# Titans attention with an FP4 feed-forward on eight cores: another order of work for the last token tiles

## Chip, cores and metric

One Trainium2 chip, eight cores. The time is device microseconds of the slowest core, median over runs. Each core runs the same program on its own part; nothing is exchanged between cores. The profile shows one execution.

## What is computed

`L0_attn_seq` is (4, 1024, 256). Attention with a test-time memory (two linear layers per head, updated chunk by chunk by gradient, momentum and decay, then read by queries), a residual and a layer norm; then a feed-forward whose inputs, weights and hidden values go through a blockwise FP4 grid, again a residual and a layer norm.

```python
def fp4_quant_dequant(x):                      # blocks of 16 along the last dim
    scale = maximum(max(abs(xb)) / 6.0, 1e-12)
    idx = searchsorted(_MID, abs(xb / scale))
    return _GRID[idx] * sign(xb) * scale
...
ss = _rmsnorm(seq, store_norm_g)
keys, values = split(ss @ w_kv)                # 8 heads of 128, chunks of 64
grads = vmap(grad(chunk_loss))(...)            # pred = silu(k @ w0) @ w1
momentum = _assoc_scan(mom_gate, -grads)
updates = _assoc_scan(1.0 - decay, momentum)
x = q @ (mem_w0 + updates[0])
vals = silu(x) @ (mem_w1 + updates[1])
vals = _rmsnorm(vals) * (mh_gamma + 1.0) * sigmoid(sr @ w_gate)
out = vals @ w_combine
...
x = _layernorm(x + attn(x))
gate, y = fp4(x) @ fp4(w_gate).T, fp4(x) @ fp4(w_up).T
x = _layernorm(x + fp4(silu(gate) * y) @ fp4(w_down).T)
```

## The kernel before

Each core owns 4 tiles of 128 tokens (half a sequence). Per tile the memory steps run for two groups of four heads; `RLAST` is the retrieval of the last tile's second group. The feed-forward of a tile `j` (0 to 3) works on hidden halves `s`: half 0 has 384 columns, half 1 has 320. In this text 1.0 means tile 1, half 0.

There are five engines, each with one queue that is worked off in the order written; semaphores join them. Nothing sorts the work at run time: the order in the tail is written by hand, engine by engine, and that order is what the change edits. The tail, from the end of the last memory update to the output, is this:

- TensorE (block `tensor`): `hidden_half(j, s, part)` (L1410) multiplies a tile's quantised tokens with the up (part 1) or gate (part 0) weights. `retrieve_vT(RLAST)` (L1290) transposes the normalised retrieved values; `combine(RLAST)` (L1382) multiplies them with `w_combine`; this result gives tile 3 its tokens. `turn(("end", 3))` (L1339) transposes tile 3's quantised tokens. `down_transposes(j, s)` (L1579) and `down(j, s)` (L1588) transpose the quantised hidden values and multiply them with the down weights.
- ScalarE (block `scalar`): `silu_gate` (L715) and `ups_out` (L722) take the two halves out of PSUM, `square_hidden` (L616) and `square_tokens` (L611) are the square inside the quantisation, `retrieve_vT` (L630) copies the turned values out, `turn` (L597) the turned tokens, `h_transposed(j, s)` (L730, and L733 for the last 64 columns) the turned hidden values.
- VectorE (block `vector`): `hidden(j, s)` is a generator of eight steps: product (L1142), block maximum (L951), scale (L954), reciprocal (L960), multiply (L963), two additions that round to the grid (L967, which waits for ScalarE's square, and L970), multiply by the scale (L975, which releases the transposes). `ffn_tokens(3)` is the same on 256 columns behind a residual (`residual`, L925) and a layer norm (L932, L935, L938, then GpSimd's power L427, then L941), with one more scale step (L956). `result(j)` adds the output of `down` (L1152) and takes the second layer norm. `go(work, n)` runs n steps of one generator, `by_turns(a, b, steps=n)` n rounds of several in turn. Such calls at the end of the block fix VectorE's order.
- GpSimd: `block_scale` and `layer_norm_scale` (L427). SyncE: one output DMA per tile after its last L941.

`hidden_half(3, ...)` needs tile 3's turned tokens; its halves are the input of `hidden(3, ...)`; the last `down` needs both halves of that.

Of the kernel before, what the change touches and what calls it, by code (L numbers as in the profile page):

```python
# [23 lines left out]
OWN = T // PARTS  # L24
# [21 lines left out]
def titans_attention_then_fp4_ffn(nc, window, own, store_g, retrieve_g, w_kv, w_q, w_step, w_mom, w_decay, w_gate,  # L46
                                  w_combine, mh_gamma, mem_w0, mem_w1, ff_gate, ff_up, ff_down, out):
    ctx = ExitStack()
    with ctx:
# [438 lines left out]
        def _(act):  # L488
# [105 lines left out]
            def turn(key):  # L594
                act.wait_ge(turn_pe, turned_before(key) + 1)
                for s, (_, rows, cols, dst) in enumerate(turn_jobs(key)):
                    ins = nc.scalar.activation(dst, turn_bank(key)[0:cols, s * P:s * P + rows], ACT.Copy)  # L597
                ins.then_inc(turn_act, 1)
# [10 lines left out]
            def square_tokens(j):  # L609
                act.wait_ge(f_x, j * (LN_OPS + QOPS - 1) + LN_OPS + TO_BLOCKS)  # L610
                nc.scalar.activation(xm, xq[j % 2], ACT.Square, scale=MAGIC_ROOT).then_inc(f_xsq, 1)  # L611

            def square_hidden(j, s):
                c0, c1 = FF_HALVES[s]
                act.wait_ge(f_hc[j % 2][s], j // 2 * HOPS + TO_BLOCKS - 1)
                nc.scalar.activation(hm[j % HIDDENS][:, c0:c1], hx[j % HIDDENS][:, c0:c1], ACT.Square,  # L616
                                     scale=MAGIC_ROOT).then_inc(f_hsq[s], 1)
# [10 lines left out]
            def retrieve_vT(r):  # L628
                act.wait_ge(pe_vT, r + 1)
                nc.scalar.activation(vT[0][:, :], b_T[:, :], ACT.Copy).then_inc(act_vT, 1)  # L630
# [79 lines left out]
            def silu_gate(j, s):  # L710
                act.wait_ge(f_gu[s], 2 * j + (2 if ups_first(j, s) else 1))
                if j >= 2:
                    act.wait_ge(f_h[s], j - 1)
                cols = FF_HALVES[s][1] - FF_HALVES[s][0]
                nc.scalar.activation(gsig[j % 2][s][:, 0:cols], gate_bank[s][:, 0:cols], ACT.Silu).then_inc(f_sig[s], 1)  # L715

            def ups_out(j, s):
                act.wait_ge(f_gu[s], 2 * j + (1 if ups_first(j, s) else 2))
                if j >= 2:
                    act.wait_ge(f_h[s], j - 1)  # L720
                cols = FF_HALVES[s][1] - FF_HALVES[s][0]
                nc.scalar.activation(ups[j % 2][s][:, 0:cols], up_bank[s][:, 0:cols], ACT.Copy).then_inc(f_up[s], 1)  # L722

            def h_transposed(j, s):
                act.wait_ge(f_hTp[s], j + 1)
                if j >= 2:
                    act.wait_ge(f_down, j - 1)
                m0, m1 = HT_BLOCKS[s]
                whole = m1 - m0 - (1 if s else 0)
                ins = nc.scalar.activation(hT[j % 2][:, m0:m0 + whole, :],  # L730
                                           hT_bank[s][:, 0:whole * P].rearrange("p (m n) -> p m n", m=whole), ACT.Copy)
                if s:
                    ins = nc.scalar.activation(hT[j % 2][0:LASTM, MT - 1, :], hT_bank[s][0:LASTM, whole * P:(whole + 1) * P], ACT.Copy)  # L733
                ins.then_inc(f_hT[s], 1)
# [11 lines left out]
            turn(("end", OWN - 2))  # L746
            silu_gate(1, 0)
            ups_out(1, 0)
            retrieve_vT(RLAST)
            ups_out(2, 1)  # L750
            square_hidden(1, 1)
            silu_gate(2, 1)
            square_hidden(1, 0)
            silu_gate(2, 0)
            ups_out(2, 0)
            for s in range(2):
                h_transposed(0, s)
            square_tokens(OWN - 1)
            for s in range(2):
                h_transposed(1, s)  # L760
            turn(("end", OWN - 1))
            square_hidden(2, 1)
            silu_gate(3, 0)
            ups_out(3, 0)
            square_hidden(2, 0)
            silu_gate(3, 1)
            ups_out(3, 1)
            square_hidden(3, 0)
            for s in range(2):
                h_transposed(2, s)  # L770
# [5 lines left out]
        def _(dve):  # L776
# [201 lines left out]
            def go(work, steps=QOPS):  # L978
                for _ in range(steps):
                    next(work, None)  # L980

            def by_turns(*works, steps=QOPS):
                for _ in range(steps):
                    for work in works:
                        next(work, None)
# [12 lines left out]
            def ffn_tokens(j):  # L998

                before = j * (LN_OPS + QOPS - 1)  # L1000
                dve.wait_ge(dve_res, HG * j + 2)
                yield from layer_norm(x1_v[:, j, :], f_x, before)
                dve.wait_ge(f_x, before + LN_OPS)
                if j >= 2:
                    dve.wait_ge(turn_pe, X_TURNED[j - 2])
                before += LN_OPS
                yield from quantise(x1_v[:, j, :], xq[j % 2], xq[j % 2], xm, x_max[:, :], x_inv[:, :], x_scale[:, :], f_x,
                                    before, ((f_xsq, j + 1), f_xq))
# [95 lines left out]
            for n in range(N0, STEPS):  # L1104
# [3 lines left out]
                tokens = ffn_tokens(X_AT[n]) if n in X_AT else iter(())  # L1108
# [60 lines left out]
            by_turns(h00, h01, steps=1)  # L1169
            go(h11, 1)  # L1170
            retrieve_low(RLAST)
            by_turns(h10, h11, steps=3)
            residual(RLAST)
            tokens = ffn_tokens(OWN - 1)
            by_turns(h10, tokens, h11, tokens, steps=1)
            by_turns(h10, tokens, h11, steps=1)
            by_turns(h10, h11, tokens, steps=1)
            by_turns(h10, tokens, h11, tokens, steps=1)
            by_turns(h10, tokens, steps=1)
            go(h21, 1)  # L1180
            go(tokens, 1)
            go(h21, 1)
            go(results[0], 1)
            by_turns(tokens, h21, steps=2)
            go(tokens, 1)
            by_turns(h20, h21, steps=4)
            by_turns(h30, h20, steps=4)
            go(results[1], 1)
            by_turns(h31, h30, steps=4)
            by_turns(h31, results[0], steps=4)  # L1190
            go(results[1], 2)
            go(results[2], 1)
# [9 lines left out]
        def _(pe):  # L1202
# [169 lines left out]
            def retrieve_vT(r):  # L1372
                pe.wait_ge(dve_vn, r + 1)
                transpose_heads(vn).then_inc(pe_vT, 1)
# [27 lines left out]
            def hidden_half(j, s, part):  # L1402

                pe.wait_ge(turn_act, X_TURNED[j])
                if j > 0:
                    pe.wait_ge((f_sig, f_up)[part][s], j)
                dst = (gate_bank, up_bank)[part][s]
                c0, c1 = FF_HALVES[s]
                for k in range(KD):
                    ins = mm(dst[:, 0:c1 - c0], xT[j][:, k, :], wgu[:, k, part * I_FF + c0:part * I_FF + c1],  # L1410
                             start=(k == 0), stop=(k == KD - 1))
                ins.then_inc(f_gu[s], 1)
# [159 lines left out]
            def down_transposes(j, s):  # L1572
                pe.wait_ge(f_hq[s], j + 1)
                if j > 0:
                    pe.wait_ge(f_hT[s], j)
                for m in range(*HT_BLOCKS[s]):
                    rows = P if m < MT - 1 else LASTM
                    c0 = (m - HT_BLOCKS[s][0]) * P
                    ins = tr(hT_bank[s][0:rows, c0:c0 + P], hx[j % HIDDENS][:, m * P:m * P + rows], ident[:, :])  # L1579
                ins.then_inc(f_hTp[s], 1)  # L1580

            def down(j, s):
                if s == 0 and j >= 2:
                    pe.wait_ge(f_y, j - 1)
                pe.wait_ge(f_hT[s], j + 1)
                for m in range(*HT_BLOCKS[s]):
                    rows = P if m < MT - 1 else LASTM
                    ins = mm(b_down[j % 2][:, 0:D], hT[j % 2][0:rows, m, :], wd[0:rows, m, :], start=(m == 0), stop=(m == MT - 1))  # L1588
                if s == 1:
                    ins.then_inc(f_down, 1)  # L1590
# [14 lines left out]
            turn(("end", OWN - 2))  # L1605
            hidden_half(1, 0, 0)
            hidden_half(1, 0, 1)
            retrieve_vT(RLAST)
            hidden_half(2, 1, 1)
            pe.wait_ge(turn_act, len(TURNS) + 1)  # L1610
            combine(RLAST)
            hidden_half(2, 1, 0)
            hidden_half(2, 0, 0)
            hidden_half(2, 0, 1)
            for s in range(2):
                down_transposes(0, s)
            for s in range(2):
                down(0, s)
            for s in range(2):
                down_transposes(1, s)  # L1620
            pe.wait_ge(dve_res, RLAST + 1)
            turn(("end", OWN - 1))
            pe.wait_ge(turn_act, len(TURNS) + 2)
# [1 line left out]
                for part in range(2):  # L1625
                    hidden_half(3, s, part)

            for s in range(2):
                down(1, s)
            for j in range(2, OWN):  # L1630
                for s in range(2):
                    down_transposes(j, s)
                for s in range(2):
                    down(j, s)
# [48 lines left out]
```

## Time and profile before

| | |
|---|---|
| median of 3 runs | 295.8 us (294.89 to 295.84) |
| profiled execution, its time | 295.73 us |
| its slowest core (core 2), first to last instruction | 293.9 us |
| all cores | 291.2 to 293.9 us |
| TensorE busy on core 2 | 276.0 us (94%) |
| VectorE busy | 229.6 us (78%) |
| ScalarE, GpSimd busy | 127.4 us (43%), 108.5 us (37%) |

TensorE's share of 94% is an average over all stages. The tail begins near 246 us of the span. In it TensorE waits in places, and the clock that it is granted is not the same on all cores. Start times below are us from the start of the span of the core that is named; a row gives start, duration, engine, line, operation, what it writes and reads, the count, and in brackets idle time just before it with the instruction that ended it.

### The profile page before, as it was taken

Reading aid. Unit: us, or ns where it says so; the run is one execution under the profiler, and the core shown is the slowest. Engines: PE = TensorE matmul, PEld = TensorE weight load, DVE = VectorE, ACT = ScalarE, POOL = GpSimd, SP = SyncE. Lnnn points to the kernel's source line nnn. Section 1 sums busy time; section 2 is a strip of 40 time slices with the busy share of each in tenths; the row PEclk is TensorE's granted clock in tenths of the full one; section 3 lists DMA queues with packets and bytes.
Section 4 is the critical chain, followed back from the end, with each engine's and each line's share of the span. In section 5 each row is a group of like instructions: output and inputs, shape, how many; then the busy total and the mean of one; then the engine's idle time right before and its main releaser. Section 6 shows DMA issues by size and latency. Waiting matters only on the chain.

```text
span 293.9 us, 5438 instructions; the slowest of 8 cores (291.2 to 293.9 us)
## 1 busy us (share of the span) xinstructions
PE 276.0 (94%) x2035; PEld 238.2 (81%) x2035; DVE 229.6 (78%) x518; ACT 127.4 (43%) x322; POOL 108.5 (37%) x135
## 2 busy tenths in 40 slices
PE   7999989999999999989999989999899999897973
PEld 6788878989998999869898988989789877574651
DVE  2557989779668782898889798987939779997583
ACT  3667274675456143334442625334252333533230
POOL 3570945315514201062607344452415445210021
PEclk9999999999999999999999999999999999998987
DMA  5999400000000000000000000000000000000001
GB/s 152 222 312 287 144 0 1 2 0 2 0 2 0 0 3 1 2 0 2 0 2 1 2 0 2 0 0 2 3 0 2 0 3 0 0 3 0 0 18 54
DMA packets 8249, 9.03 MB, mean 31 GB/s; under 512 B 1888, under 2 KB 6688, under 8 KB 8224
## 3 DMA queue, kind: packets, MB, share of 16 engines
q1 hardware_dynamic: 8224, 8.69, 10.3%
q8 instruction: 16, 0.26, 0.4%
q14 instruction: 9, 0.07, 0.1%
HBM read 8.17 MB, written 0.52 MB: 30 GB/s over the span
## 4 chain that ended last, share of the span: by engine, by line
PE 67%; DVE 20%; issue 5%; DMA 2%; ACT 2%; SPq 2%; POOL 1%; POOLq 0%; DVEq 0%
PE bank L1263 17%; PE bank L1326 9%; PE bank L1290 5%; PE bank L1296 4%; PE bank L1302 4%; PE bank L1394 4%; PE bank L1359 4%; PE bank L1347 4%; PE bank L1410 4%; PE bank L1382 3%; PE bank L1368 2%; DMA W<-L_attn_w_kv 2%; PE bank L1588 2%; PE bank L1339 2%; DVE U L1032 2%
## 5 line engine op out<-in xcount | busy, mean ns | idle before, releaser
L434 POOL TENSOR_TENSOR W<-U,w 128x512 f32<-128x512 f32 x32 | 41.2, 1289 | 36.1 <-DVE U L1032 36.1
L1032 DVE SCALAR_TENSOR_TENSOR U<-U,gates,mom 128x256 f32<-128x256 f32 x64 | 31.8, 537 | 0.0
L1019 DVE SCALAR_TENSOR_TENSOR mom<-mom,gates,bank 128x256 f32<-128x256 f32 x64 | 27.6, 473 | 1.5 <-PE bank L1394 1.5
L1263 PE MATMUL bank<-wkv_high,cur_high 128*128 128x512 f32 x64 | 28.1, 438 | 0.8 <-DVE cur_low L815 0.4
L1263 PE MATMUL bank<-wkv_high,cur_low 128*128 128x512 f32 x64 | 25.3, 395 | 0.0
L1263 PE MATMUL bank<-wkv_low,cur_high 128*128 128x512 f32 x64 | 25.2, 394 | 0.0
L416 POOL TENSOR_TENSOR vrs<-vss,neghalf 128x4 f32<-128x4 f32 x8 | 8.3, 1037 | 42.1 <-DVE vss L907 42.1
L1410 PE MATMUL bank<-wgu,raw_gate 128*128 128x320 f32 (+1 forms) x64 | 22.4, 494 | 0.6 <-ACT raw_gate L597 0.6
L400 POOL CAST cur_high<-yT 128x256 fp32r<-128x256 f32 x11 | 6.0, 542 | 40.3 <-PE bank L1263 28.3
L1410 PEld LDWEIGHTS bank<-wgu,raw_gate 128*128 128x128 f32 x64 | 12.2, 202 | 6.9 <-issue 1.7
L1296 PE MATMUL bank<-w,turned 128*128 128x128 f32 x128 | 17.3, 278 | 0.0
L1302 PE MATMUL bank<-w1T,turned 128*128 128x128 f32 x128 | 17.3, 278 | 0.0
L1296 PEld LDWEIGHTS bank<-w,turned 128*128 128x128 f32 x128 | 16.1, 191 | 1.1 <-ACT turned L647 0.3
L1052 DVE SCALAR_TENSOR_TENSOR dh<-dsl,bank 128x512 f32<-128x512 f32 x12 | 8.2, 686 | 11.1 <-PE bank L1302 11.1
L888 DVE TENSOR_TENSOR dp<-bank,lrg 128x512 f32<-128x512 f32 x16 | 11.0, 688 | 7.3 <-PE bank L1296 7.2
L1347 PE MATMUL bank<-yT,wq 128*128 128x128 f32 x128 | 16.3, 280 | 0.0
L602 ACT ACTIVATE qT<-bank 128x512 f32<-128x512 f32 x8 | 4.8, 597 | 26.0 <-PE bank L1347 26.0
L677 ACT ACTIVATE turned<-bank 128x512 f32<-128x512 f32 x8 | 4.8, 598 | 25.8 <-PE bank L1290 25.8
L1302 PEld LDWEIGHTS bank<-w1T,turned 128*128 128x128 f32 x128 | 15.7, 192 | 0.1
L1347 PEld LDWEIGHTS bank<-yT,wq 128*128 128x128 f32 x128 | 14.9, 192 | 0.8
L1359 PEld LDWEIGHTS bank<-qT,W 128*128 128x128 f32 x128 | 15.2, 192 | 0.3 <-issue 0.2
L1359 PE MATMUL bank<-qT,W 128*128 128x64 f32 x128 | 15.3, 271 | 0.0
(200 smaller groups left out, 728.2 us busy)
## 6 DMA issues: line engine op xcount, KB each, us to landing
W<-L_attn_w_kv SPq DMA_DIRECT2D x2, 512.0 KB, 8.4
mom<-L_attn_w_combine SPq DMA_DIRECT2D x1, 1024.0 KB, 14.6
wq<-L_attn_w_q SPq DMA_DIRECT2D x1, 1024.0 KB, 15.9
raw_down<-L_ffn_w_down SPq DMA_DIRECT2D x1, 704.0 KB, 12.6
raw_gate<-L_ffn_w_gate SPq DMA_DIRECT2D x1, 640.0 KB, 8.4
raw_up<-L_ffn_w_up SPq DMA_DIRECT2D x1, 640.0 KB, 8.5
W<-L_attn_w_kv SPq DMA_DIRECT2D x2, 256.0 KB, 3.8
wgu<-window SPq DMA_DIRECT2D x1, 512.0 KB, 6.3
```

Source lines behind the costliest of these rows:

```text
L434: nc.gpsimd.tensor_tensor(W_v[:, h:h + 2, c, :], u, w01[:, None, :].broadcast_to([P, 2, 2 * DH]), ALU.add).then_inc(pool_W, 1)
L1019: nc.vector.scalar_tensor_tensor(out=mom_v[:, h, :], in0=mom_v[:, h, :], scalar=gates_v[:, h, chunk:chunk + 1], in1=dW_bank[pair][c][:, e ...
L1032: nc.vector.scalar_tensor_tensor(out=u_new, in0=u_old, scalar=gates_v[:, H + h, chunk:chunk + 1], in1=mom_v[:, h, :], op0=ALU.mult, op1=AL ...
L1263: ins = mm(dst[:, :], cur_v[load % 2][x][:, k, :], w[y][:, k, c0:c0 + GW], start=(k == 0 and j == 0), stop=(stop and k == KD - 1 and j == ...
L1290: ins = tr(b_T[:, h * DH:(h + 1) * DH], src[:, h * DH:(h + 1) * DH], ident[:, :])
L1296: ins = mm(b_pred[:, hs], turned[:, hs], w01[:, DH:2 * DH], start=False, stop=(h == HPG - 1))
L1302: ins = mm(b_mix[:, hs], turned[:, hs], w1T[:, :], start=True, stop=True)
L1326: ins = mm(sum_bank[s][pair][:, (2 * e + layer) * DH:(2 * e + layer + 1) * DH], left[:, s, hs], right[:, hs], start=(i == 0 and layer == 0 ...
L1347: ins = mm(b_mix[:, h * DH:(h + 1) * DH], wq_v[:, k, c0:c0 + DH], yT_v[:, k, col:col + P], start=(k == 0), stop=(k == KD - 1))
L1359: ins = mm(b_x[:, q], W_v[:, hg * HPG + h, c, 0:DH], qT[hg][:, q], start=True, stop=True)
L1394: ins = mm(dW_bank[pair][c][:, (2 * e + layer) * DH:(2 * e + layer + 1) * DH], left[r, hs], right[r, hs], start=True, stop=True)
L1410: ins = mm(dst[:, 0:c1 - c0], xT[j][:, k, :], wgu[:, k, part * I_FF + c0:part * I_FF + c1], start=(k == 0), stop=(k == KD - 1))
```

## The change

Three edits to the order of the tail, the same instructions as before on every engine:

1. TensorE and ScalarE: half 2.1's up product stands ahead of the retrieval's transpose, one more half (2.1's gate product) between the transpose and the combine.
2. VectorE: the last tile's residual comes after two steps of `hidden(1, ...)` where it came after three, and the steps of `ffn_tokens(3)` go first; halves 2.1 and 2.0 then run as a pair. `result(1)`'s addition moves from ahead of half 3.1's product to behind half 3.0's last step.
3. TensorE and ScalarE: tile 1's transposes move from ahead of tile 3's turn to behind tile 3's four halves. ScalarE squares the tokens between the two copies of tile 0.

```diff
@@ scalar @@
             ups_out(1, 0)
+            ups_out(2, 1)
             retrieve_vT(RLAST)
-            ups_out(2, 1)
...
-            for s in range(2):
-                h_transposed(0, s)
+            h_transposed(0, 0)
             square_tokens(OWN - 1)
-            for s in range(2):
-                h_transposed(1, s)
+            h_transposed(0, 1)
             turn(("end", OWN - 1))
             square_hidden(2, 1)
             silu_gate(3, 0)
+            square_hidden(2, 0)
             ups_out(3, 0)
-            square_hidden(2, 0)
             silu_gate(3, 1)
             ups_out(3, 1)
+            for s in range(2):
+                h_transposed(1, s)
@@ vector @@
-            by_turns(h10, h11, steps=3)
+            by_turns(h10, h11, steps=2)
             residual(RLAST)
             tokens = ffn_tokens(OWN - 1)
-            by_turns(h10, tokens, h11, tokens, steps=1)
-            by_turns(h10, tokens, h11, steps=1)
...
+            go(tokens, 1)
+            by_turns(h11, tokens, h10, tokens, steps=1)
+            by_turns(h11, h10, steps=1)
+            go(h10, 1)
+            go(tokens, 5)
+            by_turns(h11, h10, tokens, steps=1)
+            by_turns(h11, tokens, h10, tokens, steps=1)
...
+            by_turns(h20, h21, steps=3)
             go(results[0], 1)
...
+            by_turns(h31, h30, steps=4)
             go(results[1], 1)
-            by_turns(h31, h30, steps=4)
@@ tensor @@
+            hidden_half(2, 1, 1)
             retrieve_vT(RLAST)
-            hidden_half(2, 1, 1)
+            hidden_half(2, 1, 0)
             pe.wait_ge(turn_act, len(TURNS) + 1)
             combine(RLAST)
-            hidden_half(2, 1, 0)
...
-            for s in range(2):
-                down_transposes(1, s)
             pe.wait_ge(dve_res, RLAST + 1)
             turn(("end", OWN - 1))
...
-            for s in range(2):
-                down(1, s)
-            for j in range(2, OWN):
+            for j in range(1, OWN):
```

VectorE around tile 3's tokens (`x` and `raw_gate`), beside half 1.1 (128x320) and half 1.0 (128x384), before:

```order
L960 RECIPROCAL h_inv<-h_inv 128x20
L925 TENSOR_TENSOR x<-bank,x 128x256
L960 RECIPROCAL h_inv<-h_inv 128x24
L932 BN_STATS bst<-x 128x6
L963 TENSOR_TENSOR yT<-yT,h_inv 128x320
L935 BN_AGGR ymv<-bst 128x2
L963 TENSOR_TENSOR yT<-yT,h_inv 128x384
L938 TENSOR_SCALAR yve<-ymv 128x1
L967 SCALAR_TENSOR_TENSOR yT<-raw_down,yT 128x320
L967 SCALAR_TENSOR_TENSOR yT<-raw_down,yT 128x384
L970 SCALAR_TENSOR_TENSOR yT<-raw_down,yT 128x320
L941 TENSOR_SCALAR x<-x,ymv,yrs 128x256
```

The same place in the change:

```order
L963 TENSOR_TENSOR yT<-yT,h_inv 128x384
L941 TENSOR_SCALAR x<-x,ymv,yrs 128x256
L951 TENSOR_REDUCE x_max<-x 128x16
L954 TENSOR_SCALAR x_inv<-x_max 128x16
L956 TENSOR_SCALAR x_scale<-x_max 128x16
L960 RECIPROCAL x_inv<-x_inv 128x16
L963 TENSOR_TENSOR raw_gate<-x,x_inv 128x256
L967 SCALAR_TENSOR_TENSOR yT<-raw_down,yT 128x320
L967 SCALAR_TENSOR_TENSOR yT<-raw_down,yT 128x384
L967 SCALAR_TENSOR_TENSOR raw_gate<-qm,raw_gate 128x256
L970 SCALAR_TENSOR_TENSOR yT<-raw_down,yT 128x320
L970 SCALAR_TENSOR_TENSOR raw_gate<-qm,raw_gate 128x256
```

The tokens' steps now stand ahead of half 1's three last steps and no longer between them and half 2's first ones.

TensorE from tile 0's transposes on, before:

```order
L1579 MATMUL bank<-ident,yT 64x128
L1588 MATMUL bank<-wd,raw_up 128x256 x6
L1579 MATMUL bank<-ident,yT 128x128 x5
L1579 MATMUL bank<-ident,yT 64x128
L1339 MATMUL bank<-ident,raw_gate 128x128 x2
L1410 MATMUL bank<-wgu,raw_gate 128x384 x4
L1410 MATMUL bank<-wgu,raw_gate 128x320 x4
L1588 MATMUL bank<-wd,raw_up 128x256 x6
```

And in the change, where the line numbers are one higher:

```order
L1580 MATMUL bank<-ident,yT 64x128
L1589 MATMUL bank<-wd,raw_up 128x256 x6
L1340 MATMUL bank<-ident,raw_gate 128x128 x2
L1411 MATMUL bank<-wgu,raw_gate 128x384 x4
L1411 MATMUL bank<-wgu,raw_gate 128x320 x4
L1580 MATMUL bank<-ident,yT 128x128 x5
L1580 MATMUL bank<-ident,yT 64x128
L1589 MATMUL bank<-wd,raw_up 128x256 x6
```

Tile 1's transposes (yT) went from ahead of the turn (raw_gate) to behind tile 3's halves.

VectorE at half 3.1's product (`dsl,dp`), before:

```order
L960 RECIPROCAL h_inv<-h_inv 128x24
L975 TENSOR_TENSOR yT<-yT,h_scale 128x384
L1152 TENSOR_TENSOR x<-bank,x 128x256
L1142 TENSOR_TENSOR yT<-dsl,dp 128x320
L963 TENSOR_TENSOR yT<-yT,h_inv 128x384
```

And in the change:

```order
L960 RECIPROCAL h_inv<-h_inv 128x24
L1142 TENSOR_TENSOR yT<-dsl,dp 128x320
L963 TENSOR_TENSOR yT<-yT,h_inv 128x384
L951 TENSOR_REDUCE h_max<-yT 128x20
L967 SCALAR_TENSOR_TENSOR yT<-raw_down,yT 128x384
L954 TENSOR_SCALAR h_inv<-h_max 128x20
L970 SCALAR_TENSOR_TENSOR yT<-raw_down,yT 128x384
L960 RECIPROCAL h_inv<-h_inv 128x20
L975 TENSOR_TENSOR yT<-yT,h_scale 128x384
L1152 TENSOR_TENSOR x<-bank,x 128x256
```

The addition of tile 1's result (L1152) no longer stands in front of half 3.1.

## Rows read from the trace of the kernel before

**Rows 1.** Cores: span and mean granted TensorE clock

```profile
core 0: 291.6 us, clock 0.995
...
core 2: 293.9 us, clock 0.983
...
core 6: 293.6 us, clock 0.994
```

**Rows 2.** Timeline of TensorE, core 0, tail

```profile
255.73 0.66 PE L1290 MATMUL bank<-ident,ax 128*128 128x128 f32 x4 [0.90 <-DVE ax L911]
258.72 3.82 PE L1410 MATMUL bank<-wgu,raw_gate 128*128 128x320 f32 x12
262.37 0.82 PE L1579 MATMUL bank<-ident,yT 128*128 128x128 f32 x6
263.50 3.05 PE L1588 MATMUL bank<-wd,raw_up 128*128 128x256 f32 x12 [0.31 <-ACT raw_up L730]
...
268.42 0.41 PE L1339 MATMUL bank<-ident,raw_gate 128*128 128x128 f32 x2 [1.06 <-DVE raw_gate L975]
269.41 4.97 PE L1410 MATMUL bank<-wgu,raw_gate 128*128 128x384 f32 x16 [0.58 <-ACT raw_gate L597]
...
283.37 0.55 PE L1579 MATMUL bank<-ident,yT 128*128 128x128 f32 x3 [0.29 <-DVE yT L975]
283.75 3.02 PE L1588 MATMUL bank<-wd,raw_up 128*128 128x256 f32 x12
```

**Rows 3.** The same halves of tile 3 on core 6 (timeline of TensorE)

```profile
269.82 6.66 PE L1410 MATMUL bank<-wgu,raw_gate 128*128 128x384 f32 x16 [0.58 <-ACT raw_gate L597]
```

**Rows 4.** Stretches of core 6: busy per engine (instructions), granted clock, DMA share, GB/s

```profile
270.00:274.00 4.00, 4.00 (x8) 2.22 (x9) 1.63 (x6) 0.57 (x2) 0.29 (x1) 0.59 0.00 0
```

**Rows 5.** Timeline of VectorE, core 0

```profile
259.38 0.36 DVE L925 TENSOR_TENSOR x<-bank,x 128x256 f32<-128x256 f32 x1
...
262.77 0.41 DVE L941 TENSOR_SCALAR x<-x,ymv,yrs 128x256 f32<-128x256 f32 x1
263.09 0.55 DVE L970 SCALAR_TENSOR_TENSOR yT<-raw_down,yT 128x384 f32<-128x384 f32 x1
263.56 0.41 DVE L951 TENSOR_REDUCE x_max<-x 128x16 f32<-128x256 f32 x1
263.89 0.48 DVE L975 TENSOR_TENSOR yT<-yT,h_scale 128x320 f32<-128x320 f32 x1
264.29 0.17 DVE L954 TENSOR_SCALAR x_inv<-x_max 128x16 f32<-128x16 f32 x1
...
267.91 0.36 DVE L975 TENSOR_TENSOR raw_gate<-raw_gate,x_scale 128x256 f32<-128x256 f32 x1
...
272.88 0.56 DVE L1142 TENSOR_TENSOR yT<-th,dp 128x384 f32<-128x384 f32 x1 [1.57 <-ACT th L722]
...
277.20 0.42 DVE L1152 TENSOR_TENSOR x<-bank,x 128x256 f32<-128x256 f32 x1 [0.91 <-PE bank L1588]
277.55 0.48 DVE L1142 TENSOR_TENSOR yT<-dsl,dp 128x320 f32<-128x320 f32 x1
...
282.82 0.49 DVE L975 TENSOR_TENSOR yT<-yT,h_scale 128x320 f32<-128x320 f32 x1
```

**Rows 6.** Stretch of core 0 from L916 to half 3.1's last step

```profile
257.06:283.31 26.25, 22.47 (x101) 15.46 (x99) 22.54 (x66) 9.59 (x27) 2.87 (x8) 1.00 0.00 1
```

**Rows 7.** Timeline of ScalarE, core 0

```profile
262.96 0.76 ACT L730 ACTIVATE raw_up<-bank 128x384 f32<-128x384 f32 x2
...
272.26 0.49 ACT L722 ACTIVATE th<-bank 128x384 f32<-128x384 f32 x1 [0.80 <-PE bank L1410]
```

**Rows 8.** Timeline of GpSimd, core 0: the power of the last tile's first norm

```profile
261.30 0.78 POOL L427 TENSOR_TENSOR yrs<-yve,neghalf 128x1 f32<-128x1 f32 x1 [1.86 <-DVE yve L938]
```

**Rows 9.** Timeline of TensorE, core 2: tile 3's halves and its `down`

```profile
268.71 6.67 PE L1410 MATMUL bank<-wgu,raw_gate 128*128 128x384 f32 x16 [0.58 <-ACT raw_gate L597]
...
285.41 3.63 PE L1588 MATMUL bank<-wd,raw_up 128*128 128x256 f32 x12 [0.28 <-ACT raw_up L730]
```

**Rows 10.** Stretch of core 2 around that `down`

```profile
282.00:286.00 4.00, 3.72 (x16) 2.47 (x15) 3.31 (x12) 1.40 (x4) 0.81 (x1) 0.81 0.00 0
```

More of the change, by code:

```diff
@@ L1171, in _ @@
             retrieve_low(RLAST)
-            by_turns(h10, h11, steps=3)
+            by_turns(h10, h11, steps=2)
             residual(RLAST)
             tokens = ffn_tokens(OWN - 1)
-            by_turns(h10, tokens, h11, tokens, steps=1)
-            by_turns(h10, tokens, h11, steps=1)
-            by_turns(h10, h11, tokens, steps=1)
-            by_turns(h10, tokens, h11, tokens, steps=1)
-            by_turns(h10, tokens, steps=1)
+            go(tokens, 1)
[5 more added lines that the diff above has]
+            by_turns(h11, tokens, h10, tokens, steps=1)
+            by_turns(h11, h10, steps=1)
             go(h21, 1)
-            go(tokens, 1)
-            go(h21, 1)
+            by_turns(h20, h21, steps=3)
             go(results[0], 1)
-            by_turns(tokens, h21, steps=2)
-            go(tokens, 1)
+            by_turns(h20, h21, steps=1)
             by_turns(h20, h21, steps=4)
             by_turns(h30, h20, steps=4)
+            by_turns(h31, h30, steps=4)
             go(results[1], 1)
-            by_turns(h31, h30, steps=4)
             by_turns(h31, results[0], steps=4)
```

## The prediction

> **What bounds the kernel now.** I read the list of cores first, then the timelines of the tail on the cores, then the stretches with the granted clock. The list says that the profiled time has two parts: core 2 spans 293.9 us, core 6 293.6, core 0 only 291.6 [rows 1]. Between cores 0 and 6 the tail shows why. Up to tile 3's halves core 6 is 0.41 us later than core 0 (269.82 against 269.41). Then the sixteen matmuls of those halves take 6.66 us on core 6 and 4.97 on core 0 [rows 2, 3], and core 6's granted clock between 270 and 274 us is 0.59 of full, so it stands at the lower level of 1.2 GHz for most of that stretch [rows 4]. That is 1.69 us. The engine had been waiting before it: 1.06 us for the tokens, 0.58 for their copy [rows 2]. 0.41 + 1.69 makes core 6's 2.0 us over core 0. Core 2 pays the same on the halves (6.67) and in addition runs its last `down` in 3.63 us where core 0 takes 3.02, at a granted clock of 0.81 [rows 2, 9, 10]; it is early otherwise. I therefore work out the new order on core 0, whose clock is undisturbed, and come back to the clock at the end.
>
> On core 0 no engine is full. TensorE waits for VectorE's tokens before the turn [rows 2]. VectorE in turn waits 1.57 us for half 3.0 to come out of PSUM, and 0.91 us for `down` of tile 1 in front of half 3.1 [rows 5]. From L916 to half 3.1's last step VectorE is busy 22.54 of 26.25 us [rows 6]. And the last transposes wait 0.29 us for VectorE's half 3.1 [rows 2], so what ends last is VectorE's chain, held up twice by TensorE, which was itself held up by VectorE. The change cuts this loop.
>
> **The change, part by part** (us of core 0's span). VectorE's price of an instruction is the distance to the next start: 0.47 for 384 columns (263.09 to 263.56), 0.33 for 256 (263.56 to 263.89), 0.40 for 320 (263.89 to 264.29), about 0.1 to 0.2 for the small ones [rows 5]. Where an instruction needs the one right before it, it starts 0.06 after its end; that is my estimate, from L1142 at 277.55 following the 0.42 us addition at 277.20 with no such need, 0.35 later [rows 5], and from the halves' own chain below.
>
> *Retrieval.* Half 2.1's up product goes into the 0.90 us that TensorE waits before the transpose at 255.73. A half of 320 columns costs 1.0 (twelve matmuls in 3.65, the distance from 258.72 to 262.37, of which eight have 384 columns) [rows 2]. The transpose moves by 0.1 at most. The gate product then fills the wait for the copy. The combine starts about 0.1 later, and 1.0 us of halves behind it is gone: tile 2's halves end at 261.4 (before 262.4). The residual L925 comes at about 259.1 in place of 259.38, because one step of two halves less stands before it; bounds 258.9 (combine not later) and 259.7 (copy and combine 0.3 later each).
>
> *Tokens.* From 259.1: L925, L932, L935, L938, each waiting for the one before, to 260.4; GpSimd's power 0.78 [rows 8] to 261.2. VectorE covers this with half 1.1's and 1.0's reciprocal and multiply and reaches L941 at 261.5. Then five steps in a row, each behind its forerunner: L941, L951, L954 with L956, L960, L963: 0.47 + 0.47 + 0.3 + 0.3 + 0.33, to 263.4. ScalarE squares to 264.0 while VectorE does L967 of both halves (0.87). Then L967 and L970 of the tokens and L970 of both halves (0.33 + 0.41 + 0.33 + 0.47) and L975 (0.36): tokens ready at 266.2. Before, L975 started at 267.91 and ended at 268.27 [rows 5]. Gain 2.1.
>
> *What is late next at the turn:* TensorE. `h_transposed(0, 0)` runs on ScalarE behind two squares and three copies, at 262.8 (before 262.96 [rows 7]); `down(0)` starts at 263.25 (before 263.50) and takes 2.98. It ends at 266.23. The square of the tokens stands between the two copies of tile 0 on ScalarE; the second copy is done at 264.5 and is needed when the first half of `down(0)` ends, 264.75, so this is hidden by 0.25 us; without that cover it would cost what the tokens are late. Tile 1's transposes (0.82 [rows 2]) no longer stand there. Turn at 266.25, halves of tile 3 at 267.25 (1.0 later, as 268.42 to 269.41 [rows 2]). Before 269.41: 2.15 us earlier.
>
> *VectorE behind the tokens.* L975 of half 1.1 and 1.0, then halves 2.1 and 2.0 as a pair through L963, with tile 0's result between: 0.87 + 0.87 + 0.87 + 0.5 + 0.33 + 0.2 + 0.87, to 270.5. ScalarE's square of half 2.0 is now ahead of `ups_out(3, 0)` but behind `silu_gate(3, 0)`, and arrives at 271.45: VectorE waits 0.4 here (zero if the silu were not in front, 0.9 if it came late). L967 to L975 of both follow, to 273.7. Half 3.0 left PSUM at 271.3 (its up product ends 2.6 after 267.25, then ScalarE's queue; before 272.26 + 0.49 [rows 7]), so the 1.57 us wait is gone with 2 us to spare. L1142, L951, L954, L960 of half 3.0 end at 275.25.
>
> *Half 3.1's product* starts at 275.25, before at 277.55 [rows 5]: 2.3 earlier. It waits for no `down` any more. Tile 1's transposes and `down(1)` now come behind tile 3's halves and end at 276.2, ahead of the result's addition at 278.5. That addition stands inside half 3.1's chain now and costs its 0.35 us there [rows 5]. From 277.55 to half 3.1's last step at 282.82 it took 5.27; now 5.65: L975 at 280.9. Gain 1.9.
>
> *The end.* TensorE has finished `down(2)` at 280.2 and tile 3's first transposes at 280.6, and waits 0.85 for half 3.1, where it waited 0.29. All that follows (transposes, last `down`, norm, output) hangs on it as before. Core 0: 291.6 − 1.9 = 289.7. Bounds: 1.3 if the residual is at its late end; 2.6 if the wait of 0.4 and 0.3 of the token chain's waits do not appear.
>
> **The clock.** TensorE's holes are now 1.0 us before `down(0)` (261.4 + 0.82 to 263.25), 0.6 before tile 3's halves, 0.3 before `down(1)`, 0.85 before the last transposes. The two holes of 1.06 and 0.58 had only the turn's 0.41 between them [rows 2]; now 3 us of `down(0)` lie between the first two. So I take core 6's 1.69 us as gone. Core 6 is then 293.6 − 1.69 − 1.9 = 290.0, and is the slowest (core 2 starts tile 3's halves at 268.71, 0.7 ahead of core 0 [rows 9]). Outside the span lie 295.73 − 293.94 = 1.8 us. 290.0 + 1.8 = 291.8. The profiled 295.73 is close to the median of 295.8, so no shift is due.
>
> The Trainium skill, "TensorE: Matmul & The Clock Gate", section "The HAM clock gate (the "warmup" mystery)", says that the gate's ratio follows how busy the engine has been recently. By that the new hole before `down(0)` can cost the clock anew; the rival below takes its price from rows. The same section reports a peak-current limit at 13/16 of the clock once three cores of a die run dense matmuls; the trace has 0.81 on core 2 late in the tail, so a denser tail may see more of it.
>
> **Rivals.**
> (a) The clock falls again on a late core, behind the hole before `down(0)` or in tile 3's halves. For it: 1.0 us of hole remains and core 6 lost its clock after 1.6. Against: core 0 had the same holes of 1.06 and 0.58 and kept it. Price: 1.69 for tile 3's halves, of which TensorE's new slack of 0.85 less the old 0.2 covers 0.6: 1.1 more. 292.9.
> (b) The loop closes elsewhere: VectorE does not reach half 3.1 early, because L967 of the halves or the residual waits longer for ScalarE than I have it (both bounds at once and 1 us more). For it: ScalarE now serves seven instructions in a row at 261 to 264.5. 293.7.
> (c) Slower than before: the lower clock over three or more stretches, from `down(0)` to `down(3)`. At half clock `down` would lose as tile 3's halves did in proportion, 1.0 of 2.98, a run of `down(0)`, halves, `down(1)`, `down(2)`, `down(3)` 1.0 + 1.69 + 1.0 + 1.0 + 1.0 = 5.7, less 0.6 of slack: 291.8 + 5.1 = 296.9. It decides from a loss of 4.9 us, so nearly every stretch must be slow. Rows against it: on core 6 the clock was back before 274 (0.59 on average over 4 us).
> (d) The reordering does nothing: VectorE was busy 22.54 of 26.25 us [rows 6], so only 3.7 us could be had; if the new waits eat all, and the clock falls as before, 295.7.
>
> **How the numbers follow.** Forecast 291.8, 0.68, own range 290.8 to 292.4 (bounds 2.6 and 1.3). (a) 0.18, (b) 0.07, (c) 0.03, (d) 0.04. Range for 8 in 10: 290.6 to 293.4, which takes in (a). A measurement of this kernel can tell about 0.3% (0.9 us) from no change. Faster: forecast, (a), (b): 0.93; same: (d) 0.04; slower: (c) 0.03.
>
> **What would show it.** Tile 3's halves starting 2.1 us earlier against the residual L925; a hole of some 1 us before `down(0)`; no wait of VectorE before L1142 of half 3.0, one of about 0.4 before L967 of half 2.0; half 3.1's product 2.3 us earlier and its last step 1.9; TensorE waiting 0.85 before the last transposes; full clock from 268 to 276 on all cores. Wrong would be: a wait before L925 or before the tokens' L967, tile 3's halves in more than 5 us, or the last transposes without a wait (then TensorE is the bound, not VectorE).

## The result, and the profile after

The changed kernel takes 291.81 us (median of 4 runs, 291.38 to 292.08) against 295.82 of the kernel before (294.89 to 296.87): ratio 0.986, 95% interval 0.983 to 0.990. The profiled execution takes 292.08. Some executions of these kernels, before or changed, are 5 to 37 us longer, with the cores of one die at a lower clock; ratios and shares of cores leave them out. The list of cores of the change:

```profile
core 0: 289.1 us, clock 0.997
core 1: 290.3 us, clock 0.995
...
core 6: 289.9 us, clock 0.997
```

Core 0 is 2.5 us shorter, core 6 3.7 us; the slowest is core 1 now. Timeline of TensorE on core 0, to be read beside [rows 2] (its turn of tile 2, L1340, is the mark that the distances further down start from):

```profile
251.58 0.44 PE L1340 MATMUL bank<-ident,raw_gate 128*128 128x128 f32 x2
251.85 3.82 PE L1411 MATMUL bank<-wgu,raw_gate 128*128 128x384 f32 x12
255.52 0.65 PE L1291 MATMUL bank<-ident,ax 128*128 128x128 f32 x4
...
261.09 0.82 PE L1580 MATMUL bank<-ident,yT 128*128 128x128 f32 x6
263.08 3.05 PE L1589 MATMUL bank<-wd,raw_up 128*128 128x256 f32 x12 [1.18 <-ACT raw_up L730]
266.07 0.44 PE L1340 MATMUL bank<-ident,raw_gate 128*128 128x128 f32 x2
267.09 4.97 PE L1411 MATMUL bank<-wgu,raw_gate 128*128 128x384 f32 x16 [0.58 <-ACT raw_gate L597]
271.89 0.82 PE L1580 MATMUL bank<-ident,yT 128*128 128x128 f32 x6
272.97 3.05 PE L1589 MATMUL bank<-wd,raw_up 128*128 128x256 f32 x12 [0.25 <-ACT raw_up L730]
275.95 0.87 PE L1580 MATMUL bank<-ident,yT 128*128 128x128 f32 x6
277.17 3.02 PE L1589 MATMUL bank<-wd,raw_up 128*128 128x256 f32 x12 [0.34 <-ACT raw_up L730]
...
280.96 0.55 PE L1580 MATMUL bank<-ident,yT 128*128 128x128 f32 x3 [0.29 <-DVE yT L975]
281.34 3.02 PE L1589 MATMUL bank<-wd,raw_up 128*128 128x256 f32 x12
```

The wait of 1.06 us for the tokens is gone; the turn follows `down(0)` at once. Twelve matmuls of halves run through where the retrieval's 0.90 us hole was. The hole moved to `down(0)`, 1.18 us. VectorE, core 0, beside [rows 5]:

```profile
258.84 0.42 DVE L925 TENSOR_TENSOR x<-bank,x 128x256 f32<-128x256 f32 x1
...
265.48 0.42 DVE L975 TENSOR_TENSOR raw_gate<-raw_gate,x_scale 128x256 f32<-128x256 f32 x1
...
271.05 0.56 DVE L967 SCALAR_TENSOR_TENSOR yT<-mom,yT 128x384 f32<-128x384 f32 x1 [0.30 <-ACT mom L616]
...
273.26 0.55 DVE L1142 TENSOR_TENSOR yT<-th,dp 128x384 f32<-128x384 f32 x1
...
274.87 0.43 DVE L1142 TENSOR_TENSOR yT<-dsl,dp 128x320 f32<-128x320 f32 x1
...
280.41 0.49 DVE L975 TENSOR_TENSOR yT<-yT,h_scale 128x320 f32<-128x320 f32 x1
```

The waits of 1.57 and 0.91 us are gone, one of 0.30 has come. And the stretch of core 0 from L916 to half 3.1's last step, beside [rows 6], then core 6 where [rows 4] had 0.59:

```profile
256.84:280.90 24.06, 21.47 (x97) 14.71 (x95) 22.99 (x66) 9.06 (x26) 2.83 (x8) 1.00 0.00 1
```

```profile
268.00:276.00 8.00, 7.75 (x32) 5.30 (x32) 7.52 (x22) 3.21 (x9) 0.87 (x3) 1.00 0.00 0
```

The same 66 instructions take 24.06 us in place of 26.25, and core 6's clock is full throughout. No core of the profile has a slow stage in the tail: tile 3's halves take 4.97 us on all eight.

**One measure for all kernels.** Cores reach the tail at times that differ by up to 3 us and that no edit here touches (the turn of tile 2 starts between 249.8 and 253.2 us over all profiles). So I compare distances from that turn. In the kernel before on core 0 it starts at 251.81:

```profile
251.81 0.44 PE L1339 MATMUL bank<-ident,raw_gate 128*128 128x128 f32 x2
```

With [rows 2] that gives 17.60 us to tile 3's halves and 31.94 to the last `down`. The change has 267.09 − 251.58 = 15.51 and 281.34 − 251.58 = 29.76. The order is worth 2.18 us on a core whose clock stays full. On each of the eight cores of a profile this distance agrees within 0.1 us unless a stage runs at the lower clock, so one profile decides on a few tenths where the medians can't.

### The profile page after: what moved, and what is told of

Its sections match the earlier page's. It is cut to its first block, busy times and chain, and to the rows that moved or that the text cites. A ratio compares the mean times of both kernels' runs of the same rounds, so it can differ in the third digit from the quotient of the medians.

```text
span 290.3 us, 5438 instructions; the slowest of 8 cores (288.2 to 290.3 us)
## 1 busy us (share of the span) xinstructions
PE 273.7 (94%) x2035; PEld 238.2 (82%) x2035; DVE 230.1 (79%) x518; ACT 127.8 (44%) x322; POOL 108.4 (37%) x135
## 4 chain that ended last, share of the span: by engine, by line
PE 70%; DVE 19%; issue 5%; ACT 2%; DMA 2%; POOL 1%; POOLq 0%; SPq 0%; DVEq 0%; ACTq 0%
PE bank L1264 19%; PE bank L1327 9%; PE bank L1291 5%; PE bank L1360 5%; PE bank L1297 5%; PE bank L1303 4%; PE bank L1395 4%; PE bank L1348 4%; PE bank L1411 3%; PE bank L1383 3%; PE bank L1369 3%; PE bank L1340 2%; DMA W<-L_attn_w_kv 2%; PE bank L1226 1%; DVE U L1032 1%
## 5 line engine op out<-in xcount | busy, mean ns | idle before, releaser
L1411 PE MATMUL bank<-wgu,raw_gate 128*128 128x320 f32 (+1 forms) x64 | 20.7, 464 | 0.6 <-ACT raw_gate L597 0.6
L1411 PEld LDWEIGHTS bank<-wgu,raw_gate 128*128 128x128 f32 x64 | 11.5, 190 | 6.0 <-ACT raw_gate L597 0.8
```

## Experiments

Ratios are to the kernel before in the same session; its median there was 295.4, 294.8 and 295.5 us in the three sessions.

**Filling the holes around tile 3's turn in the kernel before** (the clock without the order).

```diff
+            keep_clock(bank[7][:, 0:P], 8)
             pe.wait_ge(dve_res, RLAST + 1)
             turn(("end", OWN - 1))
+            keep_clock(bank[7][:, 0:P], 4)
```

> The kernel before, with eight dummy transposes of the identity in TensorE's hole ahead of tile 3's turn and four in the hole behind it; no result changes. Theory (order gives 2.2 us, the clock about 1.7): no core falls to the lower clock in tile 3's halves, so these take 5.0 us on every core, the slowest core spans about 292.2 and the time is about 294.0. Rival (the lower clock was not caused by the holes, or is not on the path of the time): the halves take 6.7 us on some cores as before and the time is 295.8 or a little more.

295.18 us, ratio 1.000 (0.998 to 1.003). The expectation, 294.0, missed: the time is no better than before, as its rival had it, though not for the rival's reason, since the halves are not slow on cores 4 to 7. Distances on cores 4 to 7 stay 17.60 to 17.63 and 31.94 to 31.97, and the halves take 4.97 us. TensorE of core 6:

```profile
265.38 1.04 PE L1418 MATMUL bank<-ident 128*128 128x128 f32 x8
266.61 0.41 PE L1339 MATMUL bank<-ident,raw_gate 128*128 128x128 f32 x2 [0.19 <-DVE raw_gate L975]
266.86 0.60 PE L1418 MATMUL bank<-ident 128*128 128x128 f32 x4
267.60 4.97 PE L1410 MATMUL bank<-wgu,raw_gate 128*128 128x384 f32 x16
...
277.77 3.02 PE L1588 MATMUL bank<-wd,raw_up 128*128 128x256 f32 x12 [1.61 <-ACT raw_up L730]
```

Cores 0 to 3 of this profile ran near 0.95 of the clock throughout, so they can't be compared. What the rows do show is a third hole, 1.61 us ahead of `down(2)`, which is in the kernel before too. On core 7 of the kernel before the clock fell there and not in the halves (`down(2)` of 4.66 us in place of 3.02):

```profile
278.79 4.66 PE L1588 MATMUL bank<-wd,raw_up 128*128 128x256 f32 x12 [1.61 <-ACT raw_up L730]
```

ScalarE makes this hole. Its queue has the square of half 3.0 ahead of the copies of tile 2 that `down(2)` needs, and the square waits for VectorE, which stands at the addition of result 1. Core 0 of the kernel before:

```profile
278.53 0.52 ACT L616 ACTIVATE raw_down<-yT 128x384 f32<-128x384 f32 x1 [3.41 <-DVE yT L963]
278.96 0.75 ACT L730 ACTIVATE raw_up<-bank 128x384 f32<-128x384 f32 x2
```

**Filling that hole too.**

```diff
                     down_transposes(j, s)
+                if j == 2:
+                    keep_clock(bank[7][:, 0:P], 12)
                 for s in range(2):
                     down(j, s)
```

> The kernel before with dummy transposes in all three large holes of its tail: eight and four around tile 3's turn as in the run before, and twelve in the hole of 1.6 us ahead of down of tile 2, where the cores fell that no longer fell in the halves. Theory (the clock's share of the gain is about 1.5 us and comes from these holes together): no core shows a stretch at the lower clock, distances between instructions on an undisturbed core stay as before, the time is 293.7. Rival (filling does not keep the clock, or the die's 0.81 takes its place): 295 or more.

294.23 us, ratio 0.996 (0.994 to 0.998). All eight cores of the profile have halves of 4.97 and a `down(2)` of 3.02 us, with distances of 17.56 to 17.61 and 31.91 to 31.95, as before. The order is untouched and the time is 1.3 us less (0.6 to 1.8 by the interval). This is the clock's price in the kernel before; the expectation had 1.5 for it, the prediction 1.69.

**VectorE's order alone** (on the kernel before, ScalarE and TensorE untouched).

> The kernel before with VectorE's new order alone. Theory: the tokens are ready 2.1 us earlier, but tile 1's transposes (0.82 us) still stand ahead of the turn, and the token square stands behind both copies of tile 0: tile 3's halves start about 1.3 us earlier and the core ends 1.1 to 1.3 earlier; without a fall of the clock about 292.7, with it 294.4. Rival (the gain is that of the moved transposes): less than 0.5 us, 295.3 or more.

293.41 us, ratio 0.995 (0.993 to 0.998). The distance to the halves is 17.21, only 0.4 less than before where I expected 1.3; to the last `down` 31.30, 0.64 less. TensorE of core 0:

```profile
265.48 0.88 PE L1580 MATMUL bank<-ident,yT 128*128 128x128 f32 x6 [0.54 <-DVE yT L975]
266.19 0.38 PE L1340 MATMUL bank<-ident,raw_gate 128*128 128x128 f32 x2
267.40 4.97 PE L1411 MATMUL bank<-wgu,raw_gate 128*128 128x384 f32 x16 [0.83 <-ACT raw_gate L597]
```

With the tokens first, half 1's last steps come later, and tile 1's transposes, still ahead of the turn, wait for them. ScalarE copies them ahead of the tokens. Before, both fell into the wait for the tokens and cost nothing. The time fell by 2.0 us (0.7 to 2.2 by the interval) and the distance by 0.64 only. I put the rest down to the clock, since fewer cores fall to the lower level (table at the end of this section). Some still do. Cores 2 and 3 of this profile run the halves in 6.67 us, behind holes of 0.54 and 0.83 us with the transposes and the turn between them.

**Tile 1's transposes behind the halves alone.**

> The kernel before with tile 1's transposes and copies behind tile 3's halves, VectorE's order as before. Theory: the turn still waits for the tokens at 267.9 us of core 0's span, so nothing starts earlier; the hole ahead of it grows from 1.06 to about 1.9 us and more cores fall to the lower clock; half 3.1 waits for down of tile 1, which is now later by the 0.8 of the transposes: 296 to 297.5. Rival (the moved transposes bring the gain): 294 or less.

298.61 us, ratio 1.012 (1.009 to 1.015): slower, more than expected. The halves start at 17.61 as before; the hole ahead of the turn is 1.86. Core 0 of this run, the only one of eight with halves of 4.97 us, starts `down(2)` at 280.25 − 251.03 = 29.22, 1.46 later than before (27.76), and its VectorE shows why:

```profile
277.88 0.42 DVE L1152 TENSOR_TENSOR x<-bank,x 128x256 f32<-128x256 f32 x1 [2.36 <-PE bank L1588]
```

Half 3.1 stands behind that addition, which waits for `down(1)`, and `down(1)` is later. The clock falls on every core, on five of them twice; core 7:

```profile
270.24 6.67 PE L1410 MATMUL bank<-wgu,raw_gate 128*128 128x384 f32 x16 [0.58 <-ACT raw_gate L597]
...
283.54 4.71 PE L1588 MATMUL bank<-wd,raw_up 128*128 128x256 f32 x12 [1.60 <-ACT raw_up L730]
```

**The change with result 1's addition put back.**

```diff
+            go(results[1], 1)
             by_turns(h31, h30, steps=4)
-            go(results[1], 1)
```

> The changed kernel with the addition of result 1 back ahead of half 3.1's product. Theory: VectorE waits there for down of tile 1, which ends about 276.0 of core 0's span, so half 3.1's product starts at about 276.3 in place of 274.9; the 0.35 us of the addition inside the half's chain is saved: 1.1 us more than the change, 292.9. Rival (its place does not matter, since the end hangs on TensorE): 291.8 plus or minus 0.3.

293.79 us, ratio 0.996 (0.994 to 0.997). The last `down` is at 31.02 on core 0, 1.26 later than in the change, near the 1.1 expected. The time is 2.0 more than the change's 291.81 of another session; I put what is left down to the clock. The hole ahead of `down(2)` is 1.61 again, and core 2 falls:

```profile
278.32 4.71 PE L1589 MATMUL bank<-wd,raw_up 128*128 128x256 f32 x12 [1.60 <-ACT raw_up L730]
```

So the addition's place has two effects: it delays VectorE's chain, and it opens the third hole.

**The addition moved alone**, on the kernel before.

> The kernel before with result 1's addition behind half 3.0's last step, and nothing else. Theory: VectorE does not wait 0.91 us for down of tile 1 any more; half 3.1's product starts 1.25 earlier, its last step 0.9 earlier, and the hole ahead of down of tile 2 shrinks from 1.6 to 0.4, so that only the holes around the turn can cost the clock: the last down starts 0.9 earlier, time 294.3. Rival (the addition's place pays only with the early tokens): less than 0.3, 295.3.

294.60 us, ratio 0.998 (0.996 to 1.000). The last `down` is at 283.02 − 252.09 = 30.93, 1.01 less, where 0.9 was expected, and the hole ahead of `down(2)` is 0.34. The time fell by 0.9, so the order alone accounts for it. The holes around the turn are there, and three of eight cores still run the halves in 6.7 us, core 6 among them:

```profile
270.12 6.66 PE L1410 MATMUL bank<-wgu,raw_gate 128*128 128x384 f32 x16 [0.58 <-ACT raw_gate L597]
```

**The change with tile 1's transposes and copies put back ahead of the turn.**

> The changed kernel with tile 1's transposes and copies back ahead of tile 3's turn. Theory: down of tile 0 and the tokens end together, so the transposes' 0.8 us push tile 3's halves 0.8 later; VectorE was to wait for nothing of them for 1.5 to 2 us, down of tile 1 no longer has transposes ahead, so the end moves by 0.0 to 0.3: 291.8 to 292.1. Rival (TensorE is the bound from the turn on): the same amount of TensorE work stands ahead of the end, so no change either at the end but half 3.1's product late by 0.8; 292.6.

292.43 us, ratio 0.992 (0.990 to 0.995). The halves start at 17.13 (core 1), 1.6 later than in the change, not 0.8: as in VectorE's order alone, the transposes wait for half 1, here 0.68 us.

```profile
266.03 0.87 PE L1580 MATMUL bank<-ident,yT 128*128 128x128 f32 x6 [0.68 <-DVE yT L975]
266.75 0.38 PE L1340 MATMUL bank<-ident,raw_gate 128*128 128x128 f32 x2
267.96 4.97 PE L1411 MATMUL bank<-wgu,raw_gate 128*128 128x384 f32 x16 [0.83 <-ACT raw_gate L597]
```

The last `down` is still only 0.45 later (30.21), since the transposes are no longer ahead of `down(1)`.

**The change with the retrieval's part undone.**

> The changed kernel with the first part undone: half 2.1's two products stand behind the retrieval's transpose and behind the combine again. Theory: the part only widens the hole of 1.18 us before down of tile 0, and its undoing moves tile 2's halves 1.0 us later into that hole; ScalarE's copies come later by 0.2 at most: within 0.3 us of 291.8. Rival (the part carries gain): 292.5 or more, since down of tile 0 starts about 0.7 later.

291.83 us, ratio 0.990 (0.987 to 0.994), against the change's own 0.986 and 0.987 in other sessions. The last `down` is at 29.92 to 29.96 on the eight cores, where the change has 29.74 to 29.78: the part is worth 0.2 us. The hole ahead of `down(0)` is 0.31 without it and 1.18 with it.

**TensorE one microsecond later.** The change with filler ahead of tile 2's transposes.

```diff
             for j in range(1, OWN):
+                if j == 2:
+                    keep_clock(bank[7][:, 0:P], 8)
```

> The changed kernel with eight dummy transposes (about 1 us) on TensorE between down of tile 1 and tile 2's transposes. As predicted (TensorE has 0.85 us of wait ahead of the last transposes and 0.3 more before down of tile 2): the wait swallows most of it, the core ends 0.2 to 0.5 later, 292.1. Rival (the trace after shows 0.29 us of wait only, so TensorE and VectorE are level at the end): the core ends 0.7 to 0.9 later, 292.6.

292.72 us, ratio 0.992 (0.989 to 0.995). TensorE of core 1:

```profile
274.86 1.09 PE L1419 MATMUL bank<-ident 128*128 128x128 f32 x8
275.79 0.82 PE L1580 MATMUL bank<-ident,yT 128*128 128x128 f32 x6
276.95 3.02 PE L1589 MATMUL bank<-wd,raw_up 128*128 128x256 f32 x12 [0.34 <-ACT raw_up L730]
279.91 0.87 PE L1580 MATMUL bank<-ident,yT 128*128 128x128 f32 x6
```

The last `down` is at 30.60, 0.84 later, for 0.93 us of filler (274.86 to 275.79). The prediction's slack is not there; the rival, level engines, holds.

**VectorE earlier.** The change with half 2.0's square ahead of tile 3's first silu, and the addition of result 1 one step further back.

> The changed kernel with two more shifts: ScalarE squares half 2.0 ahead of tile 3's first silu, and result 1's addition goes behind the first step of half 3.1's second part, into VectorE's wait for ScalarE's square. Theory: VectorE is 0.3 and then 0.3 earlier, but TensorE is nearly level, so half 3.1's last step is 0.6 earlier and the end 0.3 to 0.5: 291.4. Rival: TensorE binds altogether, no change, 291.8.

291.92 us, ratio 0.990 (0.987 to 0.992). Half 3.1's last step is 0.6 us earlier (279.66 − 251.43 = 28.23 on core 3; the change has 28.83), the last `down` at 29.74: no change. TensorE binds now, with ScalarE's copy of half 3.0 (`raw_up`) behind it:

```profile
279.94 0.88 PE L1582 MATMUL bank<-ident,yT 128*128 128x128 f32 x6
281.17 3.02 PE L1591 MATMUL bank<-wd,raw_up 128*128 128x256 f32 x12 [0.34 <-ACT raw_up L730]
```

The last `down` starts 1.23 us behind the first transposes of half 3.0. In the change it is 1.22 (280.12 to 281.34), and in the kernel before 1.22 as well (282.53 to 283.75 on core 0): there the two routes, through half 3.1 and through `down(2)`, end together.

**Both, a version meant to beat the change:** the shifts just named, tile 1's transposes in the turn's own hole of 0.58 us, and half 2.0's copy ahead of the square of half 3.0.

```diff
             turn(("end", OWN - 1))
+            for s in (1, 0):
+                down_transposes(1, s)
             pe.wait_ge(turn_act, len(TURNS) + 2)
```

> A kernel meant to beat the change: the two shifts of the run before that only moved the wait to TensorE, and in addition tile 1's transposes in TensorE's hole of 0.58 us behind tile 3's turn (half 1.1 first, as VectorE finishes it first), with their copies on ScalarE straight behind the turn's, and the copy of half 2.0 ahead of the square of half 3.0. Theory: TensorE gains 1 us on the way to down of tile 2, VectorE's half 3.1 binds again and is 0.6 earlier: the last down starts 0.5 to 0.6 earlier than in the change, time 291.2. Rival (tile 3's halves are delayed by the transposes and everything with them): 291.9 or more.

291.70 us, ratio 0.988 (0.985 to 0.990). The last `down` is at 279.99 − 250.56 = 29.43, 0.33 less than in the change. `down(2)` is 1.2 earlier, and TensorE then waits 1.11 for half 3.1, so VectorE binds again:

```profile
279.60 0.55 PE L1582 MATMUL bank<-ident,yT 128*128 128x128 f32 x3 [1.11 <-DVE yT L975]
```

The order gains 0.3 where 0.5 to 0.6 was expected; the medians can't tell it from the change:

> The changed kernel once more, on the chip of these runs, as the mark for them: ratio to before 0.986 to 0.990, 291.4 to 292.0.

291.85 us, ratio 0.987 (0.984 to 0.990), distance 29.74 to 29.78 on its eight cores, none slow in the halves or in `down(2)`.

**The clock over all executions.** A profile shows one execution, but every execution reports each core's mean granted clock. In the profiles all 20 cores with a stage at the lower level in the tail have a mean of 0.994 or less. Of the other 88 (the four cores near 0.95 aside) three have it too, and two of these lost it in their first 20 us. So the share of cores at 0.994 or less tells roughly how often the clock fell:

| kernel | cores at 0.994 or less |
|---|---|
| before, in the three sessions | 35%, 29%, 32% (of 176, 72, 184) |
| before, holes around the turn filled | 25% (19 of 76) |
| before, all three holes filled | 3% (3 of 88) |
| before, addition moved alone | 35% (28 of 80) |
| before, VectorE's order alone | 14% (11 of 80) |
| before, transposes moved alone | 100% (32 of 32) |
| the change, two sessions | 1% (1 of 72) |
| the change, addition put back | 29% (21 of 72) |
| the change, transposes put back | 8% (4 of 48) |

To close only the turn's holes, or only the third, leaves a share of 25% or more; to close both, by filler or by order, leaves 1 to 3%. The addition moved alone gains by order alone, since its share is that of the kernel before.

## Why the prediction was right, and where not

The time came out as forecast, 291.8, but not each step of it did, and two errors nearly cancel: the order was worth 2.2 us where 1.9 was forecast, the clock 1.3 where 1.69 was. Both terms are there; that the number hits to a tenth is luck. Times of the prediction are for core 0 of the kernel before, which is 0.23 us later at the turn of tile 2; I compare distances.

- *Retrieval.* The transposes did not move, the residual came where I had it (7.26 us behind the turn; I had 7.3). Worth: 0.2 us by the run without it. "Tile 2's halves end at 261.4", 1.0 earlier, is true (9.51 in place of 10.56), and the hole ahead of `down(0)` took nearly all of it, as the forecast hole of 1.0 us implied.
- *Tokens and turn.* L975 of the tokens at 265.48 is 13.90 behind the turn, and 14.0 was forecast (its end at 266.2, less 0.36); gain 2.2, forecast 2.1. Tile 3's halves: gain 2.09, forecast 2.15. `down(0)` and the tokens end together, as forecast. What I had not said is that the third part is needed by the second: with the transposes left in place, VectorE's new order gains 0.4 at the halves and not 1.3.
- *VectorE behind the tokens.* The wait of 0.4 for half 2.0's square is there (0.30 idle). Half 3.1's product is 2.45 earlier (forecast 2.3), its last step 2.18 (forecast 1.9). The chain is 0.3 shorter than I summed. The printed sum of its first steps has an error of its own: the terms give 270.7 and not 270.5.
- *The end.* Here the step "TensorE ... waits 0.85 for half 3.1, where it waited 0.29" failed. It waits 0.29, as before. That "what ends last is VectorE's chain" was already half the story for the kernel before: the route through `down(2)`, behind its hole of 1.60 us, ended at the same time. Half 3.1 came 0.3 earlier than summed, `down(2)` 0.16 later, and the rest is the end of a transpose, which I counted at its issue. TensorE and VectorE are level at the end, which the filler (0.84 of 0.93) and the two shifts (0.0) show from both sides. So rival (a)'s price of 1.1 was too low: with no slack, a fall in the halves would have cost nearly its 1.69, as it does where the addition is moved alone (last `down` at 32.61 to 32.65 in place of 30.93). Rival (c)'s price for a `down` at the lower level, 1.0, was too low as well: it takes 4.71 us in place of 3.02. The range's lower end, 290.8, does not follow from its bound either: 2.6 in place of 1.9 gives 291.1.
- *The clock.* "I take core 6's 1.69 as gone" came true, in every core of both profiles of the change. The reason was half of it. The two holes around the turn were not enough: filling them alone brought nothing; filling also the 1.61 us ahead of `down(2)` brought 1.3. The prediction's list of holes had no large one left there, but it did not name the old one, nor that the addition's move closes it. That the prediction still had the clock right is therefore in part luck. Core 6, forecast as the slowest with 290.0, spans 289.9; the slowest is core 1, 290.3, which only reaches the tail late (252.77 us). Sum: 2.2 of order and 1.3 of clock are 3.5, and the change gained 4.0 in one session and 3.6 in another.
- *Rivals.* (a) did not happen: the new hole of 1.18 us ahead of `down(0)` cost no core its clock in two profiles. (b), (c), (d) did not happen. A granted clock of 0.81, as core 2 had before [rows 10], was not seen in the tail of the change. The Trainium skill has it as a current limit that comes once three cores of a die run dense matmuls and takes the whole die ("TensorE: Matmul & The Clock Gate", "The HAM clock gate (the "warmup" mystery)"). The trace of the kernel before does not agree on the whole die: from 280 to 286 us cores 2 and 3 stand at 0.81, and cores 0 and 1 of the same die at 1.00. No run here tests how many busy cores it takes.

What stays open: why cores reach the tail up to 3 us apart, which sets the slowest core as much as these edits do. On two late cores of the profiles (turn of tile 2 at 252.56 and 252.60 us) the clock stood between 0.89 and 0.94 in the first 20 us, but core 1 of the change, later still, had it full there. Open too is why the same holes cost one core its clock and not another.

## What to carry to other kernels

When the order of work is written by hand, move the chain and what stands in front of it together: here, in distance to the last `down`, the addition alone gained 1.0 us, VectorE's whole new order (the addition in it) only 0.6, the moved transposes alone lost 1.5, and all together gained 2.2. Look for a fill-in instruction (here a result's addition) that waits for an engine ahead of a chain that does not need it; its place cost 1.3 us and kept a hole open. Before a slow clock is put down to one hole, list all holes of the stretch, and test it by filling all of them, not only the nearest.

## What was not expected of the hardware

Dummy transposes in otherwise idle time cost no distance at all (31.91 to 31.95 against 31.94) and brought 1.3 us, so a third of the gain is had without any reordering. Holes of 1.6 us were followed by the lower clock on some cores and not on others with the same schedule: the kernel before has six of eight cores with one stage at the lower level, five in the halves and one in `down(2)`. The holes of 1.18, 0.58 and 0.34 us of the change were followed by it on none of sixteen, but those of 0.54 and 0.83 us of VectorE's order alone on two of eight, so the length of single holes does not tell it.
